# Fetching the source rows of eight attention steps row by row on SyncE instead of gathering them on GpSimd

### Which function is being tuned?

```python
h = jax.nn.relu(x @ w_in + b_in)
for l in range(3):
    q = h @ wq[l]
    k = h @ wk[l]
    v = h @ wv[l]
    scores = jnp.sum(q[dst] * k[src], axis=1) * scale
    mx = jax.ops.segment_max(scores, dst, num_segments=n)
    exp = jnp.exp(jnp.clip(scores - mx[dst], -50.0, 50.0))
    ssum = jax.ops.segment_sum(exp, dst, num_segments=n)
    alpha = exp / (ssum[dst] + 1e-09)
    agg = jax.ops.segment_sum(v[src] * alpha[:, None], dst, num_segments=n)
    h = jax.nn.relu(agg @ wp[l] + bp[l] + h)
```

### Which lines change?

Eight steps of each layer (`LONE`: 56, 104, ... 392) are left out of GpSimd's loop. SP fetches their 128 source rows with 128 transfers of one row, whose addresses come from registers that it loads 32 at a time from an index row. It issues 43 of these rows behind each of its fetches for a chunk. The rows go to one of two new slots, `spare`. The index rows are written once to `step_idx` in HBM, and are read back ahead of each lone step.

```diff
+LONE = [56 + 48 * i for i in range(8)]
+BITE = 32
+A_CHUNK = 43
...
+        spare = sb("spare", [P, 2, ROW])
+
         def held(t):
 
             k = t % AHEAD
+            if t in LONE:
+                return spare[:, LONE.index(t) % 2, :]
             return rows_h[:, k, :] if k < AHEAD // 2 else rows_x[:, k - AHEAD // 2, :]
...
+        def fetch_lone(eng, n):
+
+            layer = PLAN[n][1]
+            for i, t in enumerate(LONE):
+                eng.wait_ge(x_in[3 + i % 2], 16 * (1 + layer * len(LONE) // 2 + i // 2 + 1))
+                if i >= 2:
+                    eng.wait_ge(attended, layer * STEPS + LONE[i - 2] + 1)
+                for p in range(0, P, BITE):
+                    regs = nc.values_load_multi_w_load_instructions(
+                        far_src[0:1, i % 3, p:p + BITE], engines=(eng.engine,), min_val=0, max_val=NODES - 1,
+                        skip_runtime_bounds_check_because="the indices are the graph's own")[1]
+                    for k in range(BITE):
+                        eng.dma_start(held(t)[p + k:p + k + 1, 0:D], table[bass.ds(regs[k], 1), :]).then_inc(far_in[i % 3], 16)
+                        if p + k == P - 1 and i + 2 < len(LONE):
+                            eng.dma_start(far_src[0:1, (i + 2) % 3, :], step_idx[i + 2:i + 3, :]).then_inc(x_in[3 + i % 2], 16)
+                        yield
...
                     for t in range(STEPS):
                         if layer == 0 and t == AHEAD // 2:
                             pool.wait_ge(stashed, 16 * PARTS)
+                        if t in LONE:
+                            continue
                         if t >= AHEAD:
                             pool.wait_ge(attended, layer * STEPS + t - AHEAD + 1)
...
+                        with nc.allow_non_contiguous_dma(reason="one index a row, once"):
+                            sp.dma_start(step_idx.rearrange("c p -> p c"), idx_src[:, LONE[0]::AHEAD][:, 0:len(LONE)]).then_inc(stored, 16)
...
                     chunks = before(n, ("attention",)) * NCHUNK
+                    sp.wait_ge(tabled, 16 * PARTS * tables(n))
+                    for i in range(2):
+                        sp.dma_start(far_src[0:1, i, :], step_idx[i:i + 1, :]).then_inc(x_in[3 + i % 2], 16)
+                    lone = fetch_lone(sp, n)
                     for c in range(NCHUNK):
 
                         if c >= 2:
                             sp.wait_ge(weights_turned, chunks + c - 1)
                         sp.dma_start(row_in[:, c % 2], step_rows[c * CHUNK:(c + 1) * CHUNK]).then_inc(rows_in[c % 2], 16)
+                        for _ in range(A_CHUNK):
+                            next(lone, None)
...
-                        dve.wait_ge(landed[k], 16 * (landings(n, k) + t // AHEAD + 1))
+                        if t in LONE:
+                            dve.wait_ge(far_in[LONE.index(t) % 3], lone_in(n, LONE.index(t)))
+                        else:
+                            dve.wait_ge(landed[k], 16 * (landings(n, k) + t // AHEAD + 1))
```

More of the change, by code:

```diff
@@ L103, in picked_in, with gnn_kernel @@
     return PICKED if s[:2] == ("runs", "max") and s[2] > 1 else []
-def gnn_kernel(nc, edges, runs, picks, xN, weights, biases, bias_rows, out, table, table_rel, table_typ, stash, step_rows, prefix):
+def gnn_kernel(nc, edges, runs, picks, xN, weights, biases, bias_rows, out, table, table_rel, table_typ, stash, step_idx, step_rows, prefix):
     PLAN = plan()
@@ L414, in landings @@
         def landings(n, k):
-            return (before(n, ("attention",)) * len(range(k, STEPS, AHEAD))
+            return (before(n, ("attention",)) * sum(1 for t in range(k, STEPS, AHEAD) if t not in LONE)
                     + sum(columns(s, k) + (1 if k < BLOCKS else 0) for s in PLAN[:n] if s[0] == "runs"))
@@ L442, in part, with lone_in @@
             return G[:, bass.ds(b, 1), a, :].rearrange("p o d -> p (o d)")
+        def fetch_lone(eng, n):
[13 more added lines that the diff above has]
+                        yield
+        def lone_in(n, i):
+            return 16 * (far_before(n, i % 3) + P * (PLAN[n][1] * len(range(i % 3, len(LONE), 3)) + i // 3 + 1))
         def block_regs(eng, s, count=RING):
@@ L624, in _ @@
                             sp.dma_start(out[:, part_of, :], X[:, part_of, :]).then_inc(stored, 16)
-                        sp.wait_ge(stored, 16 * (2 + PARTS))
+                        sp.wait_ge(stored, 16 * (3 + PARTS))
                 elif s[0] == "project":
@@ L639, in _ @@
                     begin(sp, n)
-                    sp.wait_ge(stored, 32)
+                    sp.wait_ge(stored, 48)
                     chunks = before(n, ("attention",)) * NCHUNK
+                    sp.wait_ge(tabled, 16 * PARTS * tables(n))
+                    for i in range(2):
+                        sp.dma_start(far_src[0:1, i, :], step_idx[i:i + 1, :]).then_inc(x_in[3 + i % 2], 16)
+                    lone = fetch_lone(sp, n)
                     for c in range(NCHUNK):
@@ L1880, in _ @@
                         V.memset(rows_h[:, :, D:ROW], 1.0)
+                        V.memset(spare[:, :, D:ROW], 1.0)
                         dve.wait_ge(stashed, 16 * PARTS)
@@ L2045, in _ @@
                             if b % TRS == 0:
-                                dve.wait_ge(x_in[b // TRS], 32)
+                                dve.wait_ge(x_in[b // TRS], 32 + (8 * LAYERS * len(LONE) if b // TRS >= 3 else 0))
                             ready[b] = mark(V.tensor_tensor(X[:, b, :], X[:, b, :], B[:, b, :], ALU.add))
@@ L2130 @@
                             ("table_typ", (REL8 * NODES, D), F32), ("stash", (P, BLOCKS, D), F32),
-                            ("step_rows", (SPAD, 4, P), F32), ("prefix", (TILES * P + P + 1, D), F32)):
+                            ("step_idx", (len(LONE), P), I32), ("step_rows", (SPAD, 4, P), F32), ("prefix", (TILES * P + P + 1, D), F32)):
         args.append(nc.dram_tensor(name, shape, dt, kind="Internal").ap())
```

### Where does the old version spend its time?

The page is one execution under the profiler, slowest core; times in us unless marked ns, Lnnn a source line. Parts: engine busy times, 40 slices in busy tenths (PEclk is TensorE's granted clock), DMA queues, the critical chain, the costliest instruction groups (busy, mean ns, idle before and its releaser), DMA issues.

```text
span 6017.8 us, 64715 instructions
## 1 busy us (share of the span) xinstructions
PE 3199.3 (53%) x15422; PEld 2265.3 (38%) x15422; DVE 2837.6 (47%) x8700; ACT 1734.1 (29%) x4725; POOL 3227.7 (54%) x3289
## 2 busy tenths in 40 slices
PE   3130376765776667777677776777790001891100
PEld 2020255554655455454454454544470000441000
DVE  6644233234332357666576664666753332113333
ACT  1000256652666433233323233223340000440000
POOL 5757455544555434666356663566506766007675
PEclk6565688887888778988899987899995555995555
DMA  4546445444454422333223322233216554125565
GB/s 166 180 144 215 147 152 169 160 155 137 146 169 154 137 96 65 88 89 88 73 71 88 88 84 71 73 88 87 83 49 207 187 188 159 62 117 187 169 194 180
DMA packets 280170, 776.97 MB, mean 129 GB/s; under 512 B 64641, under 2 KB 103810, under 8 KB 275842
## 3 DMA queue, kind: packets, MB, share of 16 engines
q0 software_dynamic: 157104, 429.21, 25.1%
q1 hardware_dynamic: 122706, 343.62, 14.9%
HBM read 455.64 MB, written 316.93 MB: 128 GB/s over the span
## 4 chain that ended last, share of the span: by engine, by line
PE 26%; DVE 16%; issue 10%; another core or an unknown queue 7%; ACT 2%; POOL 2%; DVEq 1%; DMA 1%; POOLq 0%; ACTq 0%; SPq 0%
DVE HC L1744 10%; PE PS L1314 10%; PE PS L1306 6%; PE PS L1240 3%; PE PS L1008 2%; POOL HC L508 2%; DVE HC L1987 2%; PE PS L1295 1%; DVE work L1931 1%; DVE W L1923 1%; PE PS L1403 1%; PE PS L1202 1%; PE PS L1002 1%; DVE score L1931 1%
## 5 line engine op out<-in xcount | busy, mean ns | idle before, releaser
L508 POOL DMA_INDIRECT HC<-table,run_max x1113 | 1097.5, 986 | 847.9 <-issue 300.7
L1744 DVE SCALAR_TENSOR_TENSOR HC<-HC,run_rst 128x256 f32<-128x256 f32 x1890 | 916.6, 485 | 1005.5 <-DVE HC L1744 350.4
L484 POOL DMA_INDIRECT HC<-table,idx_src x648 | 641.4, 990 | 699.0 <-PE PS L1314 300.0
L1115 PE MATMUL PS<-AM,ring 128*128 128x256 f32 x3000 | 800.4, 430 | 379.9 <-ACT ring L718 252.3
L1115 PEld LDWEIGHTS PS<-AM,ring 128*128 128x128 f32 x3000 | 635.8, 217 | 544.2 <-ACT ring L718 245.8
L484 POOL DMA_INDIRECT X<-table,idx_src x600 | 593.7, 989 | 307.9 <-issue 134.9
L1306 PE MATMUL PS<-AM,work 128*128 x3744 | 679.7, 295 | 113.3 <-DVE score L1931 58.8
L1987 DVE SCALAR_TENSOR_TENSOR HC<-HC,fcol,PS 128x257 f32 x1248 | 588.2, 471 | 199.3 <-PE PS L1314 118.9
L508 POOL DMA_INDIRECT HC<-table_typ,run_typ x391 | 379.5, 971 | 458.0 <-DMA table_typ<-HC 296.6
L508 POOL DMA_INDIRECT HC<-table_rel,run_rel x391 | 389.1, 995 | 324.5 <-DMA table_rel<-AM 181.8
L1148 PE MATMUL PS<-ident,HC 128*128 128x128 f32 x10 | 3.1, 413 | 1017.7 <-DVE HC L1744 835.0
(11 more groups left out here) (261 smaller groups left out, 4352.5 us busy)
## 6 DMA issues: line engine op xcount, KB each, us to landing
prefix<-HC SPq DMA_DIRECT2D x485, 512.0 KB
table_typ<-HC SPq DMA_DIRECT2D x18, 1024.0 KB, 3.8
HC<-table,run_max POOLq DMA_INDIRECT x1113
HC<-table,idx_src POOLq DMA_INDIRECT x648
X<-table,idx_src POOLq DMA_INDIRECT x600
HC<-table_rel,run_rel POOLq DMA_INDIRECT x391
HC<-table_typ,run_typ POOLq DMA_INDIRECT x391
table_typ<-AM SPq DMA_DIRECT2D x6, 1024.0 KB, 3.8
```

Source lines behind the costliest of these rows:

```text
L484: pool.indirect_dma_start(held(t)[:, 0:D], None, table, bass.IndirectOffsetOnAxis(ap=idx_src[:, t:t + 1], axis=0)).then_inc(landed[t % AHE ...
L508: pool.indirect_dma_start(run_slot(k), None, src, bass.IndirectOffsetOnAxis(ap=run_idx[s[1]][:, j:j + 1], axis=0)).then_inc(landed[k], 16)
L1115: last = nc.tensor.matmul(PS[:, (2, 5)[c % 2], 0:D], quads[:, (QUADS * x + g) % 4, b % 4, :], A[:, b, :], start=(b == 0), stop=(b == BLOCK ...
L1744: V.scalar_tensor_tensor(run_slot(k), run_slot((j - 1) % SLOTS), run_rst[:, j:j + 1], fresh, fade, join).then_inc(pooled, 1)
```

### How long did it take before?

| What | Value |
|---|---|
| Median of three runs | 6014.55 us |
| Profiled execution, its own time | 6019.81 us |
| Span of its trace | 6017.8 us |
| PE, DVE, ACT, POOL busy | 3199.3, 2837.6, 1734.1, 3227.7 us |
| Indirect gathers of the attention layers (L484) | 648 + 600, first at 2178.2 us, last at 4349.6 us |
| SP's transfers waiting, 2300 to 2800 us | 331.5 us for PE, 126.0 us for "remote" |

### What did the forecast say?

The chain TensorE, VectorE and back was taken to set the 1.52 us attention step, with SP off the path; 0 to 10 us won from 24 fewer gathers. Forecast 6012 us, range 5985 to 6130.

### What happened to the run time?

The kernel takes 6429.64 us after the change (6421.34 to 6455.12, 8 runs) and 6014.71 us before it (8 runs): 1.07 times as long, with a 95% interval of 1.0682 to 1.0718, or 415 us more. The forecast was 6012 us, with a range of 5985 to 6130 us.

The account below looks back on a forecast made before the run.

Parts of the forecast that it names:

- SP's price for a row: Attention layers: a one-row transfer costs SP about 0.5 us, so 43 rows take 22 us, fitting 16 steps of 24 us.
- The gap behind the 0.07 us for a register: VectorE's gap of 1.17 us, in which it loads 16 index registers; read as 0.07 us for each.
- The term for the registers: SP's loading of index registers for the one-row transfers, estimated at 0.07 us each.
- The other side: A row costing SP 0.6 us or more: SP paces every attention chunk, about 6150 us; chance slower by over 0.2%: 0.39.
- GpSimd was taken to follow TensorE: Attention layers: GpSimd mostly waits for TensorE's slots, so of 30 us for 24 gathers only 0 to 10 us is won.

### Why was the prediction wrong?

**The main cause.** While GpSimd gathers, SyncE (SP) cannot issue 1,024 one-row transfers in the time of an attention layer. The change asks for 128 rows in every 48 steps, which took 73 us before; SP needs 91.8 us for them, and the lone steps, those whose rows SP fetches, are exactly that far apart in the trace after. That is 19 us more for each of the 21 stretches between the eight lone steps of the three layers, about 395 us of the 421 us by which the attention layers grew; the rest lies before the first and behind the last lone step of a layer. The kernel as a whole took 415 us more. With four rows in one transfer the kernel was at 0.9983 of the time before, and with half as many lone steps at 1.0005: only a quarter, or half, of the transfers, and no loss.

**The step that failed: SP's price for a row.** A row is one transfer of 1 KB with its index register, and SP issues 43 of them per chunk of 16 steps. The prediction put 0.5 us on a row: 0.32 to 0.42 us for a transfer, 0.07 us for its register and a guess of 0.05 to 0.1 us for address arithmetic. On that, 43 rows were 22 us and fitted into a chunk of 24 us. Measured were 0.64 us for a row and 0.066 us for its register (2.1 us for 32), 0.71 us in all, and 43 rows took 30 us. With every gather taken out of the attention layers a row was 0.41 us and 0.066 us, 0.48 us. So the total was near for a chip on which GpSimd gathers nothing, but partly by luck: the transfer itself took 0.23 us and not 0.32 to 0.42 us, and the other instructions and gaps of a row 0.18 us and not 0.05 to 0.1 us. Of the two transfers from which the price was read, the one at 10 us of the trace before brought one row (0.42 us), the one at 5980 us 128 rows in 128 KB (0.32 us), and no gather ran at either. The gap behind the 0.07 us for a register is put down to TensorE in the trace, so that term, too, came out with some luck.

The trace before has single transfers beside gathers too, and they would not have given the right price. In the trace before, SP's 78 fetches of attributes lie in the attention layers, one by one, and 39 of them begin during a gather (duration ns min/median/max, first and last start):

```profile
L646 SPq DMA_DIRECT2D work<-step_rows x78: 302/302/423, 2266.9 to 4346.3; - x78
```

The longest took 423 ns; after the change, where the same fetches stand in SP's train of rows, it took 719 ns, and seven took 700 ns or more. What the prediction had no term for is a hold of 0.7 us that SP meets again and again when it issues without a pause while gathers run; it can fall on a register move too. Where gathers followed each other closely, 31 rows took 22 us without their register load, 0.71 us each; over a whole lone step, with GpSimd's pauses, it was the 0.64 us above. The rise over the run without gathers is 28 us per lone step (91.8 against 63.5 us), more than the 19 us that the layer lacked. Had a row cost 0.48 us, a lone step would have held SP for 63.5 us, as it did without gathers, and fitted into the 73 us of the kernel before.

The term for the registers held. The `tensor_load` floor in the DMA page of the Trainium skill ("DMA: Bandwidth & Descriptors", section "Latency and other measured facts") is about 600 ns; the shortest here took 617 ns, near it. A typical load of 32 registers took 2.06 us, against 2.2 us by the estimate of 0.07 us each.

**The other side was named, but priced too low.** The prediction said that if a row cost 0.6 us or more, SP would set the pace of every chunk, and gave about 6150 us. That SP would set the pace is what came. Its price was that of a row only just over the limit, 2 us a chunk; the chunks grew from 24.3 to 30.6 us, 6.3 us each.

**GpSimd was taken to follow TensorE.** The prediction expected 0 to 10 us from the 24 gathers left out, since GpSimd waited for slots and ran 16 steps ahead of the scores. With the gathers left out alone, and nothing in their place, the kernel was at 0.9939 (0.9919 to 0.996), 36 us less (24 to 48 by the interval), about 1.5 us for each gather. With no gathers at all in these layers it was at 0.9426, although SP still set the pace. So gathers take part in the 1.5 us of a step, even though GpSimd's own 1.25 us for one left idle time. A wait for slots did not show that it was a follower. How gathers lengthen the step is not shown: the product of VectorE that gives the scores took 0.41 us with gathers and without them. Their bytes are not it: with half of them the kernel was at 0.9976. After the change SP's 415 us hide this gain.

**What stays open.** Which part of the chip the gathers and SP's instructions share was not found, nor why the 78 single fetches before the change met no hold. Splitting each row into 16 pieces was meant to test whether a single DMA engine is the narrow place, but the packet count stayed at 286322, so that remains untested. Whether the same holds stop TensorE and VectorE and so lengthen a step was not tried either.

### What carries over to other kernels?

Read the price of an issue from a train of issues that runs beside what the rest of the chip will do: in a train a row took 0.41 us without gathers and 0.64 us on average with them, while single transfers between gathers, 302 to 423 ns, showed nothing of it. An engine that is counted as idle because issuing is not busy time has a rate of its own; add up its instructions over the stage, and leave a margin: here 22 us of 24 us did not cover a price that was 0.2 us off. What decides is the number of transfers, not their bytes: with four rows in each the kernel was back at the time before. And an engine that waits for a slot can still be on the path; leaving out a few of its instructions, with nothing in their place, is the run that tells.

### What did the runs show of the hardware that was not expected?

- SP's instructions, issued without a pause, are held while GpSimd gathers: a register move took 29 ns at the median and at the maximum without gathers, and up to 757 ns with them; a one-row transfer 224 to 297 ns without, and up to 1414 ns with them.
- Single transfers showed no hold: 78 of SP in the same layers, before the change, took 302 to 423 ns, 39 of them begun during a gather.
- In GpSimd's pauses of some 8 us the rows are at once 0.41 us apart again, so the hold is bound to gathers that are being issued at that moment.
- Gathers of 512 B a row pace the layer nearly as gathers of 1 KB do: 0.9976 of the time at 46 instead of 88 GB/s.
- Each gather left out gave about 1.5 us (1.0 to 2.0 by the interval), while GpSimd spends 0.95 us in one and 0.30 us between two.
